# Sorted messages of a graph layer: buckets rounded up to 256 rows in place of 512, each half of a loaded group added by itself

## The chip, the cores and the metric

One Trainium2 chip, one of its cores. The metric is the device time of one execution in microseconds. DVE is VectorE, PE is TensorE, ACT is ScalarE, POOL is GpSimd, SP is the engine that issues most transfers. An engine's name with a q behind it (DVEq) is the engine's sequencer: it reads the instructions, works on registers and branches, and hands the rest to the engine.

## The reference, cut to what matters

6250 nodes with 128 features, 106250 edges sorted by `dst`. Three graph convolutions come first, then a layer norm, and then the layer that the change touches:

```python
h = x @ W_in2f
Wij = ssp(f_ij @ W_f1 + b_f1) @ W_f2 + b_f2
Wij = Wij * rcut_ij[:, None]
x_ij = h[idx_j] * Wij                                # idx_j is dst of the graph
agg = jax.ops.segment_sum(x_ij, idx_i, num_segments=n_atoms)   # idx_i is src, not sorted
out = ssp(agg @ W_o1 + b_o1) @ W_o2 + b_o2
```

The sum runs over `src`, and the edges stand in the order of `dst`. So the messages `x_ij` have to be brought into another order before they are summed.

## The kernel before, in words

Edges go through the program in 208 groups (`GROUPS`) of 512 (`GROUP`), each group as 4 tiles (`TILES`) of 128 rows. Three convolutions with tables of nodes take the first two thirds of the time. The last layer has four stages of its own:

- **Routing** (L1420 to L1529). The nodes are cut into 49 buckets (`NB`) of 128 nodes each. DVE counts the edges of each bucket by `src`, rounds each count up to whole groups of 512 rows (L1442, L1443), and adds these up to where each bucket starts. A mask (L1470), a product on PE (L948) and L1473 make `node_base`: for each of the `SORTED` = 258 groups the first node of its bucket. Then 104 steps on DVE, PE, ACT and POOL find each edge's row in the sorted order. In each of the steps ACT issues one transfer of zeros (L706) into a group of the table `sorted_messages`, so that rows that no message fills are zero.
- **Filter** (L1531). For each group the messages are made, and POOL scatters them into `sorted_messages`, a row of 129 words for each message (L532); the last word is the node's place in its bucket.
- **Adding up the sorted groups** (L1562 to L1588), the stage of this case. SP loads group g (L454) into one of 6 places (`SLOTS`). DVE builds a one-hot matrix of 128 x 4 x 128 words from the last words of the rows (L1567, written to one of two places in `M`). PE multiplies each of the 4 tiles of rows with its 4 one-hot tiles and sums them in one 128 x 128 tile of `PX` (L1021; each product is two instructions in the trace, so 8 for a group). DVE reads the group's first node from `node_base` into a register (L1575) and adds the tile to 128 columns of `agg` from there (L1580).
- **Output** (L1590 on): two products with a softplus between them, a norm, and the store.

What sets the order in the stage: each engine goes through its own program in order and waits on semaphores. DVE's step g builds the one-hot matrix of group g once the group has landed and the products of g - 2 are done (L1564 to L1570), and then adds group g - 2 (`add_sorted`), which waits for its products (`s_seg1`) and for the add before it (`s_acc1`). PE's step g waits for the one-hot matrix of g and for the add of g - 3 (L1017 to L1019). Six steps are written out with constants for g; then a loop of 42 turns with six steps each follows, in which g comes from a register; then two adds alone.

Of the kernel before, what the change touches and what calls it, by code (L numbers as in the profile page):

```python
# [20 lines left out]
F32 = mybir.dt.float32  # L21
BF16 = mybir.dt.bfloat16
I32 = mybir.dt.int32
ALU = mybir.AluOpType
ACT = mybir.ActivationFunctionType

P = 128
NODES, EDGES, D, H, RBF, LAYERS = 6250, 106250, 128, 256, 20, 3
TILES = 4
GROUP = TILES * P  # L30
UNROLL = 4
GROUPS = -(-EDGES // (GROUP * UNROLL)) * UNROLL
# [4 lines left out]
CHUNK = 512  # L37
# [3 lines left out]
NB = -(-NODES // P)  # L41
STEP = 8
STEPS = GROUPS * TILES // STEP
CLEARS = STEPS
TAIL = CLEARS - NB
PER_CHUNK = STEPS // CHUNKS
SLOTS = 6
SORTED = -(-(GROUPS + NB) // SLOTS) * SLOTS
assert CLEARS >= NB + SORTED - GROUPS
SPARE = SORTED + NB  # L50
ROW = D + 1
LOG2 = float(np.log(2.0))
EPS = 1e-5
# [4 lines left out]
def build(nc, xT, xN, src, dst, rcut, fT, phi_w1, phi_b1, phi_w2, phi_b2, psi_w1, psi_b1, psi_w2,  # L58
          psi_b2, psi_b2_last, proj_w, proj_b, w_in2f, w_f1, b_f1, w_f2, b_f2, w_o1, b_o1, w_o2, b_o2, out):
    ctx = ExitStack()  # L60
    with ctx:
# [6 lines left out]
        def sem(name):  # L68
            return ctx.enter_context(nc.semaphore(name))
# [3 lines left out]
        A3_d = [nc.dram_tensor(f"A_table{l}", [NPAD * 3, H], BF16, kind="Internal").ap() for l in range(LAYERS)]  # L73
        hf3_d = nc.dram_tensor("filter_table", [NPAD * 3, D], BF16, kind="Internal").ap()
        hf_edge_d = nc.dram_tensor("filter_rows_by_edge", [EDGE_TILES * P, D], F32, kind="Internal").ap()
        sorted_d = nc.dram_tensor("sorted_messages", [(SPARE + NB) * GROUP, ROW], F32, kind="Internal").ap()


        w1 = sb("w1", [P, LAYERS, 2 * H])
# [21 lines left out]
        ones = sb("ones", [P, P])  # L101
# [27 lines left out]
        M = sb("M", [P, 2, TILES * H])  # L129
        S = sb("S", [P, 3, P])  # L130

        agg = sb("agg", [P, 3, NPAD])
# [38 lines left out]
        def part(n, dt=F32):  # L171

            at = taken[0]
            taken[0] += n
            assert taken[0] <= 2 * NPAD
            words = zone[:, at:at + n]
            return words if dt == F32 else words.bitcast(dt)
# [10 lines left out]
        groups_b, ends, ends2, starts, full = part(NB), part(NB), part(NB), part(NB), part(NB)  # L188
        groups_i = part(NB, I32)
        zero_list_f = part(CLEARS)  # L190
        col_end = part(1)
# [6 lines left out]
        rcut_t = part(TABLE)  # L198
        loc_f = part(GROUPS * TILES)
        place_i = part(GROUPS * TILES, I32)  # L200
        iota_t = part(SORTED)
        zero_rows = part(ROW)
        zero_list = part(CLEARS, I32)
        node_base = part(SORTED, I32)
        ends_last = [ends, ends2][(NB - 1).bit_length() % 2 - 1]

        rows = G[:, :, 0:TILES * ROW].rearrange("p u (t w) -> p u t w", w=ROW)
        sorted_rows = G[:, :, :].rearrange("p u w -> p (u w)")[:, 0:SLOTS * TILES * ROW].rearrange(
            "p (u t w) -> p u t w", u=SLOTS, w=ROW)
        hot128 = M[:, :, 0:TILES * P].rearrange("p s (t n) -> p s t n", n=P)  # L210

        PX = ps("PX", [P, 4, 512])
# [79 lines left out]
        s_tb = sem("group_buckets")  # L292
# [7 lines left out]
        s_clear = sem("gaps_cleared")  # L300
# [11 lines left out]
        s_row = [sem(f"sorted_in{i}") for i in range(SLOTS)]  # L312
        s_hot128 = sem("bucket_nodes_hot")
        s_seg1 = sem("x_ij_summed")
        s_acc1 = sem("agg1_added")
        s_o1 = sem("o1_ready")
        s_oa = sem("o_act_step")
# [158 lines left out]
        def _(pool):  # L476
# [17 lines left out]
                               base=-1, pattern=[[1, P]], channel_multiplier=-1).then_inc(s_pool0, 1)  # L494
            pool.affine_select(out=not_below[:, :], in_=not_below[:, :], compare_op=ALU.is_ge, fill=0.0,
                               base=0, pattern=[[-1, P]], channel_multiplier=1).then_inc(s_pool0, 1)
            pool.affine_select(out=ident[:, :], in_=ident[:, :], compare_op=ALU.not_equal, fill=1.0,
                               base=0, pattern=[[-1, P]], channel_multiplier=1).then_inc(s_pool0, 1)
# [38 lines left out]
            for l in range(LAYERS):  # L537
# [5 lines left out]
                with pool.If(any_outside(pool)):  # L543
# [3 lines left out]
                    with pool.Fori(0, EDGE_TILES, 1) as t:  # L547
# [4 lines left out]
                            out=far_B, out_offset=None, in_=B_d[l][:, :],  # L552
# [13 lines left out]
            with pool.Fori(0, CHUNKS, 1) as k:  # L566
                pool.wait_ge(s_z, (LAYERS - 1) * CHUNKS + k + 1)
                pool.tensor_copy(agg[:, 0, chunk(k)], zeros[:, 0:1].to_broadcast([P, CHUNK])).then_inc(s_zero, 1)
            pool.iota(iota_t, pattern=[[1, SORTED]], base=0, channel_multiplier=0,
                      allow_small_or_imprecise_dtypes=True).then_inc(s_zero, 1)  # L570
            pool.memset(zero_rows, 0.0).then_inc(s_zero, 1)

# [33 lines left out]
        def _(act):  # L606
# [88 lines left out]
            def copies_of_chunk(k, first=False):  # L695
                act.wait_ge(s_x1p, k + 1)
                act.activation(m_b, PX[:, 0, :], ACT.Copy).then_inc(s_x1T, 1)
                for n in range(PER_CHUNK):
                    at = k * PER_CHUNK + n
                    act.wait_ge(s_pre, at + 1)  # L700
                    if not (first and n < 2):
                        act.wait_ge(s_mul, at - 1)
                    act.activation(prefix[:, n % 2, :], PX[:, 3, 0:NB], ACT.Copy).then_inc(s_ps, 1)

                    to = act.value_load(zero_list[0:1, bass.ds(at, 1)], min_val=0, max_val=SPARE + NB - 1)
                    act.dma_start(sorted_d[bass.ds(to * GROUP, GROUP), :].rearrange("(t p) w -> p t w", p=P),  # L706
                                  zero_rows.unsqueeze(1).to_broadcast([P, TILES, ROW])).then_inc(s_clear, 16)

            copies_of_chunk(0, first=True)
            with act.Fori(1, CHUNKS, 1) as k:  # L710
# [66 lines left out]
        def _(pe):  # L777
# [167 lines left out]
            pe.matmul(PX[:, 3, 0:NB], first_row[:, :], starts, start=True, stop=True, skip_group_check=True)  # L945
            pe.matmul(PX[0:NB, 2, 0:1], ends_last, first_row[:, 0:1], start=True, stop=True).then_inc(s_run, 1)
            pe.wait_ge(s_mask, 1)
            pe.matmul(PX[:, 2, 0:SORTED], ones[0:NB, :], M[0:NB, 0, 0:SORTED], start=True, stop=True).then_inc(s_tb, 1)  # L948

            def sort_step(n, s):  # L950
                pe.wait_ge(s_ob, n + 1)
# [62 lines left out]
            def sum_sorted(i, u):  # L1014

                g = i * SLOTS + u
                pe.wait_ge(s_hot128, g + 1)  # L1017
                if not (isinstance(g, int) and g < 3):
                    pe.wait_ge(s_acc1, g - 2)  # L1019
                for j in range(TILES):  # L1020
                    mm = pe.matmul(PX[:, u % 3, 0:P], sorted_rows[:, u, j, 0:D], hot128[:, u % 2, j, :],  # L1021
                                   start=(j == 0), stop=(j == TILES - 1))
                mm.then_inc(s_seg1, 1)

            for u in range(SLOTS):
# [32 lines left out]
        def _(dve):  # L1058
# [364 lines left out]
            def after(ins):  # L1423

                steps[0] += 1
                ins.then_inc(s_rt, 1)
                dve.wait_ge(s_rt, steps[0])
# [11 lines left out]
                                  accum_out=many[:, b:b + 1]).then_inc(s_cnt, 1)  # L1439
                dve.wait_ge(s_cnt, b + 1)  # L1440
            dve.wait_ge(s_tot, 1)
            after(dve.tensor_scalar(groups_i, PX[:, 0, 0:NB], float(GROUP - 1), None, ALU.add))  # L1442
            after(dve.tensor_scalar(groups_i, groups_i, 9, None, ALU.arith_shift_right))  # L1443
            after(dve.tensor_copy(groups_b, groups_i))

            summed, d, pair = groups_b, 1, [ends, ends2]
            while d < NB:
# [2 lines left out]
                summed, d, pair = pair[0], 2 * d, pair[::-1]  # L1450
            assert summed is ends_last
            after(dve.tensor_tensor(out=starts, in0=summed, in1=groups_b, op=ALU.subtract))
            after(dve.tensor_scalar(starts, starts, float(GROUP), None, ALU.mult))
            dve.tensor_scalar(full, groups_b, 1.0, None, ALU.min).then_inc(s_start, 1)
            dve.wait_ge(s_start, 1)

# [10 lines left out]

            dve.wait_ge(s_run, 1)
            after(dve.tensor_copy(col_end[0:NB, :], PX[0:NB, 2, 0:1]))
            dve.tensor_scalar(M[0:NB, 0, 0:SORTED], iota_t[0:NB, :], col_end[0:NB, :], None,  # L1470
                              ALU.is_ge).then_inc(s_mask, 1)
            dve.wait_ge(s_tb, 1)
            after(dve.tensor_scalar(node_base[0:1, :], PX[0:1, 2, 0:SORTED], float(P), None, ALU.mult))  # L1473


            by_step = bucket_f.rearrange("p (s t) -> p s t", t=STEP)
# [95 lines left out]
                    add_sorted(g - 2, (u - 2) % 3)  # L1572

            def add_sorted(g, s):
                b = dve.value_load(node_base[0:1, bass.ds(g, 1)], min_val=0, max_val=NB * P)  # L1575
                dve.wait_ge(s_seg1, g + 1)
                if not (isinstance(g, int) and g < 1):
                    dve.wait_ge(s_acc1, g)
                window = agg[:, 0, bass.ds(b, P)]
                dve.tensor_tensor(out=window, in0=window, in1=PX[:, s, 0:P], op=ALU.add).then_inc(s_acc1, 1)  # L1580

            for u in range(SLOTS):
                sorted_step(0, u, behind=u >= 2)
# [84 lines left out]
```

## Time and profile before

| | |
|---|---|
| median of 3 runs | 5432.06 us (5429.17 to 5433.97) |
| the profiled execution | 5430.2 us |
| its span, first to last instruction | 5428.4 us |
| mean granted PE clock | 0.814 of 2.4 GHz |
| busy share of the span | PE 79%, POOL 64%, DVE 61%, ACT 37% |
| routing, from the table of node bases to the last step | 3730 to 3950 us |
| filter and scatter | 3950 to 5037 us |
| adding up the sorted groups, DVE's first one-hot to PE's first product of the output | 5040.08 to 5337.45 us |
| output | 5337 to 5428 us |

In this profile a start time is counted from the span's start. A row of an engine gives when the engine's own work ran; a row of DVEq gives the sequencer's work for it. Where the sequencer is late, the engine's idle time is put down to "issue": it waited for nothing that the profile shows.

### The profile page before, as it was taken

What the parts mean: (1) busy time and instruction counts of PE and PEld (TensorE: products, weight loads), DVE (VectorE), ACT (ScalarE), POOL (GpSimd) and SP (SyncE); (2) the same over time, 40 slices, a digit from 0 to 9 for tenths busy, and PEclk for the clock granted to TensorE, in tenths of its full rate; (3) what the DMA queues carried; (4) which work ended last, traced back from release to release, by engine and by line L of the source; (5) the groups of instructions that cost most, each with busy time, mean ns of one, the idle gap of its engine ahead of it and who ended that gap; (6) DMA issues with size and microseconds to landing.
All of it is one profiled execution on the core that took longest, in us unless ns stands there. A gap on an engine that the chain in (4) does not pass through costs nothing.

```text
span 5428.4 us, 101923 instructions
## 1 busy us (share of the span) xinstructions
PE 4268.3 (79%) x22674; PEld 2606.0 (48%) x22674; DVE 3284.3 (61%) x10722; ACT 2008.5 (37%) x3274; POOL 3450.5 (64%) x3610
## 2 busy tenths in 40 slices
PE   4777777777787778787877777882578889999896
PEld 1555555543444444443444444452555555566784
DVE  5555555568555555556555555568866666666677
ACT  2444444432333333332333333320155555555001
POOL 4777777743777777755777777732567777777000
PEclk9999999999888888888888888895566665555997
DMA  5444444423444444434444444422622222222783
GB/s 196 118 118 118 117 118 118 117 82 118 118 118 118 117 118 118 118 96 134 118 117 118 117 118 118 117 70 60 161 73 66 65 66 66 66 66 64 208 232 92
DMA packets 528414, 604.31 MB, mean 111 GB/s; under 512 B 103305, under 2 KB 430378, under 8 KB 528254
## 3 DMA queue, kind: packets, MB, share of 16 engines
q0 software_dynamic: 146432, 382.32, 23.8%
q1 hardware_dynamic: 327038, 194.16, 12.6%
q10 hardware_dynamic: 54912, 27.48, 2.1%
q8 instruction: 10, 0.16, 0.0%
q14 instruction: 22, 0.18, 0.0%
HBM read 461.80 MB, written 141.86 MB: 111 GB/s over the span
## 4 chain that ended last, share of the span: by engine, by line
POOL 44%; issue 33%; PE 8%; DVE 7%; DMA 3%; DVEq 2%; ACT 1%; POOLq 1%; ACTq 0%; SPq 0%
POOL G L529 37%; POOL sorted_messages L532 5%; DMA sorted_messages<-G,idx 3%; PE PX L1021 2%; DVE M L1567 1%; PE PX L938 1%; PE PX L1000 1%; POOL A3st L510 1%; DVE agg L1438 1%; DVE agg L1410 1%; DVE inv L1298 1%; DVEq L1575 1%; DVE G L1547 1%; DVE hot L1221 1%; PE PX L856 1%
## 5 line engine op out<-in xcount | busy, mean ns | idle before, releaser
L529 POOL DMA_INDIRECT G<-B_table,idx x2496 | 2362.2, 946 | 769.8 <-issue 758.8
L1249 DVE TENSOR_TENSOR M<-PX,G 128x1024 f32<-128x1024 f32 x624 | 764.0, 1224 | 1471.6 <-DMA G<-B_table,idx 1469.1
L819 PE MATMUL PO<-M,hot 128*42 128x256 f32 x4992 | 1485.0, 451 | 0.0
L639 ACT ACTIVATE M<-M 128x1024 f32<-128x1024 f32 x624 | 659.4, 1057 | 1621.7 <-DVE M L1249 1621.7
L532 POOL DMA_INDIRECT sorted_messages<-G,idx x832 | 814.0, 978 | 272.2 <-issue 218.2
L810 PE MATMUL PT<-ident_b,hot 128*126 128x128 bf16 x3332 | 401.3, 250 | 733.2 <-DVE hot L1221 726.6
L819 PEld LDWEIGHTS PO<-M,hot 128*42 128x42 f32 x4992 | 621.9, 135 | 527.9 <-issue 224.4
L1221 DVE TENSOR_SCALAR hot<-iota,dst_f 128x126 bf16<-128x126 bf16 x3336 | 812.5, 274 | 5.7
L623 ACT ACTIVATE hotT<-PT 126x512 bf16<-126x512 bf16 x833 | 497.3, 597 | 742.3 <-PE PT L810 742.3
L810 PEld LDWEIGHTS PT<-ident_b,hot 128*126 128x126 bf16 x3332 | 298.9, 156 | 922.8 <-DVE hot L1221 778.6
L1220 DVE TENSOR_SCALAR hot<-iota,dst_f 128x42 f32<-128x42 f32 x2504 | 632.3, 259 | 0.0
L844 PE MATMUL PX<-A,hotT 126*128 126x256 bf16 x2496 | 426.8, 299 | 25.1 <-DMA A<-A_table 23.0
L832 PE MATMUL PO<-ident,S 128*128 128x42 f32 x2912 | 426.1, 283 | 10.0 <-ACT S L630 10.0
L832 PEld LDWEIGHTS PO<-ident,S 128*128 128x128 f32 x2912 | 384.0, 196 | 13.2 <-ACT S L630 13.2
L1000 PEld LDWEIGHTS PX<-wf,agg 128*128 128x128 f32 x1664 | 372.1, 308 | 16.3
L938 PE MATMUL PX<-agg,wf 20*128 20x512 f32 x418 | 371.6, 983 | 8.6 <-DMA agg<-in_fT 8.6
L1000 PE MATMUL PX<-wf,agg 128*128 128x128 f32 x1664 | 365.3, 394 | 0.0
L844 PEld LDWEIGHTS PX<-A,hotT 126*128 126x128 bf16 x2496 | 207.9, 104 | 303.9 <-issue 228.3
L1021 PE MATMUL PX<-M,G 128*128 128x128 f32 x2064 | 280.1, 289 | 34.5 <-DVE M L1567 34.5
L1021 PEld LDWEIGHTS PX<-M,G 128*128 128x128 f32 x2064 | 251.4, 192 | 63.3 <-issue 49.3
L510 POOL TENSOR_TENSOR A3st<-M,A3st 128x512 bf16<-128x512 f32 x78 | 90.2, 1156 | 259.6 <-DVE A3st L1208 259.6
L630 ACT ACTIVATE S<-PO 42x256 f32<-42x256 f32 (+1 forms) x624 | 247.4, 396 | 20.8 <-PE PO L824 11.0
(198 smaller groups left out, 4140.9 us busy)
## 6 DMA issues: line engine op xcount, KB each, us to landing
G<-sorted_messages SPq DMA_DIRECT2D x258, 258.0 KB, 3.3
G<-B_table,idx POOLq DMA_INDIRECT x2496
A<-A_table SPq DMA_DIRECT2D x624, 63.0 KB
A_table<-A3st SPq DMA_DIRECT2D x78, 384.0 KB, 2.5
sorted_messages<-agg ACTq DMA_DIRECT2D x104, 258.0 KB, 4.0
B_table<-M SPq DMA_DIRECT2D x78, 256.0 KB, 2.4
sorted_messages<-G,idx POOLq DMA_INDIRECT x832
agg<-in_fT SPq DMA_DIRECT2D x209, 40.0 KB
```

Source lines behind the costliest of these rows:

```text
L529: pool.indirect_dma_start(out=G[:, u, j * H:(j + 1) * H], out_offset=None, in_=B_d[l][:, :], in_offset=at).then_inc(s_G[u], 16)
L532: pool.indirect_dma_start(out=sorted_d[:, :], out_offset=at, in_=rows[:, u, j, :], in_offset=None).then_inc(s_G[u], 16)
L639: act.activation(M[:, u % 2, :], M[:, u % 2, :], ACT.Relu).then_inc(s_M, 1)
L810: mm = pe.transpose(PTb[s][0:WIN3, j * P:(j + 1) * P], hot3[:, s, j, :], ident_b[:, :])
L819: mm = pe.matmul(PO[0:WIN, s, 0:H], hot[:, u4, j, :], M[:, s, j * H:(j + 1) * H], start=(j == 0), stop=(j == TILES - 1))
L832: mm = pe.matmul(PO[:, s, 3 * P + h * WIN:3 * P + (h + 1) * WIN], S[:, h, :], ident[:, 0:WIN], start=True, stop=True)
L844: mm = pe.matmul(PX[:, 2 * (u % 2) + j // 2, (j % 2) * H:(j % 2 + 1) * H], hotT[:, u % 2, j * P:(j + 1) * P], A3[:, u, :], start=True, sto ...
L1000: mm = pe.matmul(PX[:, 2 + u % 2, j * D:(j + 1) * D], sp_b[:, u % 2, j * P:(j + 1) * P], wf2[:, :], start=False, stop=True, skip_group_che ...
L1021: mm = pe.matmul(PX[:, u % 3, 0:P], sorted_rows[:, u, j, 0:D], hot128[:, u % 2, j, :], start=(j == 0), stop=(j == TILES - 1))
L1220: dve.tensor_scalar(hot[:, u4, j, :], iota1[:, :], col, None, ALU.is_equal)
L1221: last = dve.tensor_scalar(hot3[:, s, j, :], iota3[:, :], col, None, ALU.is_equal)
L1249: dve.tensor_tensor(out=M[:, u % 2, :], in0=PX[:, 2 * (u % 2):2 * (u % 2) + 2, :].rearrange("p b f -> p (b f)"), in1=G[:, u, :], op=ALU.ad ...
```

## The change

A bucket's count is rounded up to a whole number of halves of 256 rows (`HALF`). The table is still loaded and multiplied in groups of 512 rows, now two halves each, and the halves of a group may belong to two buckets. `SORTED`, the number of loaded groups, goes from 258 to 234, and `HALVES` is 468. PE sums tiles 0 and 1 of a group in one 128 x 128 tile of `PX` and tiles 2 and 3 in the one beside it. DVE reads two bases for each group and makes two adds; the second waits for the first by a semaphore of its own (`s_half`), since both may write the same columns. The loop of the stage has 38 turns where it had 42. The transfers of zeros cover 256 rows each; there are still 104.

```diff
-SORTED = -(-(GROUPS + NB) // SLOTS) * SLOTS
-assert CLEARS >= NB + SORTED - GROUPS
-SPARE = SORTED + NB
+HALF = GROUP // 2
+SORTED = -(-(2 * GROUPS + NB) // (2 * SLOTS)) * SLOTS
+HALVES = 2 * SORTED
+assert CLEARS >= NB + HALVES - 2 * GROUPS
+assert HALVES <= CHUNK
+SPARE = HALVES + NB
...
-                    act.dma_start(sorted_d[bass.ds(to * GROUP, GROUP), :].rearrange("(t p) w -> p t w", p=P),
-                                  zero_rows.unsqueeze(1).to_broadcast([P, TILES, ROW])).then_inc(s_clear, 16)
+                    act.dma_start(sorted_d[bass.ds(to * HALF, HALF), :].rearrange("(t p) w -> p t w", p=P),
+                                  zero_rows.unsqueeze(1).to_broadcast([P, TILES // 2, ROW])).then_inc(s_clear, 16)
...
-            pe.matmul(PX[:, 2, 0:SORTED], ones[0:NB, :], M[0:NB, 0, 0:SORTED], start=True, stop=True).then_inc(s_tb, 1)
+            pe.matmul(PX[:, 2, 0:HALVES], ones[0:NB, :], M[0:NB, 0, 0:HALVES], start=True, stop=True).then_inc(s_tb, 1)
...
                 for j in range(TILES):
-                    mm = pe.matmul(PX[:, u % 3, 0:P], sorted_rows[:, u, j, 0:D], hot128[:, u % 2, j, :],
-                                   start=(j == 0), stop=(j == TILES - 1))
+                    half = j // 2
+                    mm = pe.matmul(PX[:, u % 3, half * P:(half + 1) * P], sorted_rows[:, u, j, 0:D],
+                                   hot128[:, u % 2, j, :], start=(j % 2 == 0), stop=(j % 2 == 1))
...
-            after(dve.tensor_scalar(groups_i, PX[:, 0, 0:NB], float(GROUP - 1), None, ALU.add))
-            after(dve.tensor_scalar(groups_i, groups_i, 9, None, ALU.arith_shift_right))
+            after(dve.tensor_scalar(groups_i, PX[:, 0, 0:NB], float(HALF - 1), None, ALU.add))
+            after(dve.tensor_scalar(groups_i, groups_i, 8, None, ALU.arith_shift_right))
...
             def add_sorted(g, s):
-                b = dve.value_load(node_base[0:1, bass.ds(g, 1)], min_val=0, max_val=NB * P)
+                b = [dve.value_load(node_base[0:1, bass.ds(2 * g + half, 1)], min_val=0, max_val=NB * P)
+                     for half in range(2)]
                 dve.wait_ge(s_seg1, g + 1)
                 if not (isinstance(g, int) and g < 1):
                     dve.wait_ge(s_acc1, g)
-                window = agg[:, 0, bass.ds(b, P)]
-                dve.tensor_tensor(out=window, in0=window, in1=PX[:, s, 0:P], op=ALU.add).then_inc(s_acc1, 1)
+                first, second = (agg[:, 0, bass.ds(b[half], P)] for half in range(2))
+                dve.tensor_tensor(out=first, in0=first, in1=PX[:, s, 0:P], op=ALU.add).then_inc(s_half, 1)
+                dve.wait_ge(s_half, g + 1)
+                dve.tensor_tensor(out=second, in0=second, in1=PX[:, s, P:2 * P], op=ALU.add).then_inc(s_acc1, 1)
```

What it makes of the order shows on DVE at two places. The first is one step of the loop of the stage (the step of the third place, u = 2). TENSOR_LOAD brings the base into a register, ISA and REGISTER_ALU are the sequencer's work on registers, M is the one-hot matrix, and agg<-agg,PX is the add. Before:

```order
L1566 REGISTER_ALU [waits sorted_in2]
L1567 TENSOR_TENSOR M<-agg,G 128x512 [waits x_ij_summed]
L1575 ISA
L1575 TENSOR_LOAD agg
L1575 ISA x2
L1580 ISA [waits agg1_added,x_ij_summed]
L1580 TENSOR_TENSOR agg<-agg,PX 128x128
```

And the same step with the change:

```order
L1571 REGISTER_ALU [waits sorted_in2]
L1572 TENSOR_TENSOR M<-agg,G 128x512 [waits x_ij_summed]
L1580 ISA
L1580 TENSOR_LOAD agg
L1580 ISA x3
L1580 TENSOR_LOAD agg
L1580 ISA x2
L1586 ISA [waits agg1_added,x_ij_summed]
L1586 TENSOR_TENSOR agg<-agg,PX 128x128
L1588 ISA [waits first_half_added]
L1588 TENSOR_TENSOR agg<-agg,PX 128x128
```

The seven rows become eleven: a second address, load and check stand between the first load and the first add, and behind the first add a register operation waits for it before the second add. All of it stands ahead of the next step's one-hot matrix.

The second place is the first add behind the loop, where g is a constant. Before:

```order
L1575 TENSOR_LOAD agg
L1575 ISA x2
L1580 ISA [waits agg1_added,x_ij_summed]
L1580 TENSOR_TENSOR agg<-agg,PX 128x128
L1575 TENSOR_LOAD agg
```

And with the change:

```order
L1580 TENSOR_LOAD agg
L1580 ISA x2
L1580 TENSOR_LOAD agg
L1580 ISA x2
L1586 ISA [waits agg1_added,x_ij_summed]
L1586 TENSOR_TENSOR agg<-agg,PX 128x128
L1588 ISA [waits first_half_added]
L1588 TENSOR_TENSOR agg<-agg,PX 128x128
```

Here the second load needs no row for its address; the rest is as in the loop.

## Rows read from the trace of the kernel before

**Rows 1.** Busy time by stretch: PE, PEld, DVE, ACT, POOL; PE clock; DMA share, GB/s.

```profile
5040.90:5044.60 3.70, 3.68 (x17) 3.70 (x18) 1.67 (x3) 0.00 (x0) 0.00 (x0) 0.50 0.92 253
5060.00:5320.00 260.00, 246.01 (x1825) 220.51 (x1824) 205.94 (x457) 0.00 (x0) 0.00 (x0) 1.00 0.89 232
```

**Rows 2.** Groups of instructions from 5060 to 5320 us: busy us, mean ns, idle before.

```profile
L1567 DVE TENSOR_TENSOR M<-agg,G 128x512 f32<-128x512 f32 x229 | 156.9, 685 | 11.8 <-issue 11.8
L1580 DVE TENSOR_TENSOR agg<-agg,PX 128x128 f32 x228 | 65.5, 287 | 42.3 <-issue 24.1 <-PE PX L1021 15.0
```

**Rows 3.** Chain of waits, one step of the loop: start us, us, what.

```profile
5188.40 0.07 DVE agg L1580
...
5188.54 0.06 DVEq L1575
5188.61 0.33 DVE M L1567
...
5188.97 0.19 DVEq L1575
...
5189.20 0.02 DVEq L1575
...
5189.27 0.02 DVEq L1578
...
5189.34 0.05 DVEq L1580
...
5189.43 0.08 DVE agg L1580
```

**Rows 4.** Instructions of L1575, 5060 to 5320 us: ns min/median/max, first and last start.

```profile
L1575 DVEq TENSOR_LOAD <-agg x228: 298/301/326, 5060.6 to 5319.8; - x114
```

**Rows 5.** Timeline of DVE over one turn of the loop: start us, us, what.

```profile
5186.42 0.68 DVE L1567 TENSOR_TENSOR M<-agg,G 128x512 f32<-128x512 f32 x1
5187.35 0.29 DVE L1580 TENSOR_TENSOR agg<-agg,PX 128x128 f32 x1 [0.25 <-PE PX L1021]
...
5191.53 0.29 DVE L1580 TENSOR_TENSOR agg<-agg,PX 128x128 f32 x1 [0.17 <-issue]
5192.12 0.69 DVE L1567 TENSOR_TENSOR M<-agg,G 128x512 f32<-128x512 f32 x1 [0.31 <-issue]
5193.07 0.29 DVE L1580 TENSOR_TENSOR agg<-agg,PX 128x128 f32 x1 [0.25 <-issue]
5193.27 0.68 DVE L1567 TENSOR_TENSOR M<-agg,G 128x512 f32<-128x512 f32 x1
```

**Rows 6.** Instructions of L1263, and DVE's idle time before them (us, times).

```profile
L1263 DVEq FUSED_REGOPS  x22: 69/72/75, 3606.1 to 5401.6; - x22
...
  DVE st L1260: 3.4, 22
```

**Rows 7.** Timeline at the stage's start and end.

```profile
5040.08 1.52 DVE L1567 TENSOR_TENSOR M<-agg,G 128x512 f32<-128x512 f32 x2 [15.57 <-DMA G<-sorted_messages]
...
5044.78 0.69 DVE L1567 TENSOR_TENSOR M<-agg,G 128x512 f32<-128x512 f32 x1 [0.64 <-PE PX L1021]
...
5047.92 0.69 DVE L1567 TENSOR_TENSOR M<-agg,G 128x512 f32<-128x512 f32 x1
...
5336.28 0.29 DVE L1580 TENSOR_TENSOR agg<-agg,PX 128x128 f32 x1 [0.69 <-DVE agg L1580]
5337.11 0.29 DVE L1580 TENSOR_TENSOR agg<-agg,PX 128x128 f32 x1 [0.55 <-DVE agg L1580]
...
5337.45 1.13 PE L1033 MATMUL PX<-agg,wo 128*128 128x512 f32 x2 [1.09 <-DVE agg L1580]
```

**Rows 8.** Timeline of PE in the routing.

```profile
3731.18 1.22 PE L948 MATMUL PX<-M,ones 49*128 49x258 f32 x2 [0.78 <-DVE M L1470]
```

**Rows 9.** Transfers of L706, issue to landing.

```profile
DMA to landing us min/median/max: 2.7/4.0/5.9
```

More of the change, by code:

```diff
@@ L75, in build @@
         hf_edge_d = nc.dram_tensor("filter_rows_by_edge", [EDGE_TILES * P, D], F32, kind="Internal").ap()
-        sorted_d = nc.dram_tensor("sorted_messages", [(SPARE + NB) * GROUP, ROW], F32, kind="Internal").ap()
+        sorted_d = nc.dram_tensor("sorted_messages", [(SPARE + NB) * HALF, ROW], F32, kind="Internal").ap()
         w1 = sb("w1", [P, LAYERS, 2 * H])
@@ L200, in build @@
         place_i = part(GROUPS * TILES, I32)
-        iota_t = part(SORTED)
+        iota_t = part(HALVES)
         zero_rows = part(ROW)
         zero_list = part(CLEARS, I32)
-        node_base = part(SORTED, I32)
+        node_base = part(HALVES, I32)
         ends_last = [ends, ends2][(NB - 1).bit_length() % 2 - 1]
@@ L314, in build @@
         s_seg1 = sem("x_ij_summed")
+        s_half = sem("first_half_added")
         s_acc1 = sem("agg1_added")
@@ L568, in _ @@
                 pool.tensor_copy(agg[:, 0, chunk(k)], zeros[:, 0:1].to_broadcast([P, CHUNK])).then_inc(s_zero, 1)
-            pool.iota(iota_t, pattern=[[1, SORTED]], base=0, channel_multiplier=0,
+            pool.iota(iota_t, pattern=[[1, HALVES]], base=0, channel_multiplier=0,
                       allow_small_or_imprecise_dtypes=True).then_inc(s_zero, 1)
@@ L1452, in _ @@
             after(dve.tensor_tensor(out=starts, in0=summed, in1=groups_b, op=ALU.subtract))
-            after(dve.tensor_scalar(starts, starts, float(GROUP), None, ALU.mult))
+            after(dve.tensor_scalar(starts, starts, float(HALF), None, ALU.mult))
             dve.tensor_scalar(full, groups_b, 1.0, None, ALU.min).then_inc(s_start, 1)
@@ L1469, in _ @@
             after(dve.tensor_copy(col_end[0:NB, :], PX[0:NB, 2, 0:1]))
-            dve.tensor_scalar(M[0:NB, 0, 0:SORTED], iota_t[0:NB, :], col_end[0:NB, :], None,
+            dve.tensor_scalar(M[0:NB, 0, 0:HALVES], iota_t[0:NB, :], col_end[0:NB, :], None,
                               ALU.is_ge).then_inc(s_mask, 1)
             dve.wait_ge(s_tb, 1)
-            after(dve.tensor_scalar(node_base[0:1, :], PX[0:1, 2, 0:SORTED], float(P), None, ALU.mult))
+            after(dve.tensor_scalar(node_base[0:1, :], PX[0:1, 2, 0:HALVES], float(P), None, ALU.mult))
             by_step = bucket_f.rearrange("p (s t) -> p s t", t=STEP)
```

## The prediction

> **What bounds the stage now.** Nearly all of the change lies in the stage that adds up the sorted groups, so its rows come first. It runs from DVE's first one-hot matrix at 5040.08 us to PE's first product of the output at 5337.45 us [rows 7]: 297.4 us for 258 groups. In between, a turn of the loop (six groups) takes 5193.27 - 5186.42 = 6.85 us [rows 5], or 1.14 us a group.
>
> The busy times leave two engines close to the bound. PE is busy for 246 of 260 us, DVE for 206 of them, and the transfers take 0.89 of the 16 engines' time [rows 1]. By these shares one would say PE. The chain of waits tells more. Within a step it never goes to PE or to a transfer: from one add (5188.40) to the next (5189.43) are 1.03 us, written as 1.04 below, and they are DVE's sequencer's [rows 3]. The one-hot matrix is handed over 0.2 us after the add starts. Then the sequencer reads the base into a register (0.30 us, [rows 4]), reworks it (the piece of 0.19 us), checks it, goes through two waits and an address, and only then hands over the add: 0.82 us after the start of the one-hot matrix. The matrix takes 0.685 us [rows 2], and DVE is idle from its end to the add, an idle time that the profile puts down mostly to "issue". So the register work is hidden behind the one-hot matrix but for its last 0.15 us. PE's pace (8 products at 0.135 us, 1.08 us a group [rows 1]) is nearly the same, so a saving on DVE alone would give little, while anything added to DVE's sequencer is paid in full.
>
> A turn is 6 x 1.04 = 6.24 us and 0.6 more. At the branch 0.59 us pass from an add to the next matrix in place of 0.2, and then 0.95 to the add in place of 0.82 [rows 5], 0.5 us in all; the other 0.1 is a wait for PE a step later (the row at 5187.35 [rows 5]).
>
> **The second base.** The change puts a second address, load, rework and check between the first load and the first add. In the chain the same pieces take from 5188.54 to 5189.27 [rows 3]: 0.73 us. They stand one behind the other in the sequencer's program, and in the chain it works them off in that order. Nothing covers them: the one-hot matrix ends before the first add is handed over already. Bounds: below, the 0.30 us of the load alone [rows 4], if the rest ran inside the first base's; above, the 0.83 us between the last two adds of the kernel [rows 7], which are a load, its rework and check, and an add's two waits. I take 0.73, the row of the same pieces at the same place.
>
> **The second add.** It waits for the first through a register operation that the sequencer must do. The first add takes 0.287 us [rows 2]. Behind a wait of the same shape (L1263 waits for DVE's own L1260 with a register operation) DVE is idle for 3.4 / 22 = 0.155 us, 0.07 of it that operation [rows 6]; the add's own is 0.05 [rows 3]. So 0.287 + 0.155 - 0.02 = 0.42 us from the first add to the second. Bounds: below 0.2 us, the distance from an add to a matrix that does not wait for it [rows 3]; above 0.44. I take 0.42.
>
> On the price of such a wait the Trainium skill speaks otherwise. "VectorE: DVE Perf Modes", section "The DRAIN you can't avoid", says that a semaphore between two DVE instructions costs nothing beyond the pipe's flush. By that the two adds would stand 0.29 us apart, 0.13 less than by the rows, 0.13 x 234 = 30 us less in the sum. Rows 6 go against it where the waiting instruction's address comes from a register.
>
> **The sum.** A step takes 1.04 + 0.73 + 0.42 = 2.19 us. Nobody is late next: PE needs 1.08 us a group at the granted clock of 1.00 and 3.70 / 17 x 8 = 1.74 us at 0.50, its level of 1.2 GHz, where it begins the stage [rows 1]. Both lie under 2.19, so PE's clock, which may well fall as PE waits half of the time, costs nothing here. The transfers have twice the time. A turn is then 6 x 2.19 + 0.5 = 13.64 us (the wait for PE goes), and 38 turns are 518.3 us.
>
> The six steps ahead of the loop take 7.84 us (5040.08 to 5047.92 [rows 7]). Four adds in them grow by the second add and by a load without address work: 0.73 less the address piece and its gap, about 0.65, and 0.42, so 4 x 1.07 = 4.3. Of that 0.7 is covered by the wait for PE at 5044.78 (0.64 of idle time, [rows 7]): 11.4 us. What stands behind the loop is 297.4 - 7.84 - 42 x 6.85 = 1.9 us and grows by 2 x 1.07: 4.0 us. The stage: 11.4 + 518.3 + 4.0 = 533.7 us, 236.3 more than now. The 24 groups fewer are in it: at the old pace they alone would give 24 x 1.14 = 27 us back.
>
> **The other edits.** The product with 468 columns in place of 258 goes from 1.22 us [rows 8] to at most 1.22 x 468 / 258 = 2.2, and the mask and the bases beside it are shorter and grow in the same way, some 0.3 together; all stand in one chain: +1.2 us. Half as large transfers of zeros: ACT issues as many, at the same cost, and nothing waits for them but POOL at the stage's end. That wait is worth at most what one takes to land, 4.0 us in the middle [rows 9], and the filter's first loads wait for the table of filters stored then too; I take 0, and keep a gain of up to 2 us. POOL's scatter writes as many rows of the same size: 0.
>
> In all +237.5 us. The profiled execution took 5430.2 us, 1.8 more than its span; it would take 5668. The median of the runs stands 1.9 us above it: 5669.6 us.
>
> With the loads at 0.65 and the second add at 0.33 a step is 2.02 us, the turns 38 x 12.62 = 479.6, and the total 40 us lower. With 0.83 and 0.44 a step is 2.31, a turn 14.36, and the total 28 us higher. So 5630 to 5698 is the forecast's own range.
>
> **Rivals.**
> - *The second load runs beside the first* or under the matrix, and only the second add is paid. A step is 1.04 + 0.42 = 1.46 us if PE stays at 2.4 GHz: 38 x (6 x 1.46 + 0.5) = 352 us and 11 around it, 66 more than now, 5499 us. If PE falls to 1.2 GHz its 1.74 us bind: 234 x 1.74 + 10 = 417, 5553 us. For it speaks that the load begins while DVE works on the matrix; against, that the next add of the chain starts only when the whole row of pieces is through, and that in the new order the second load stands behind the rework of the first. 6%. The Trainium skill has a rule for it: "Advanced Engine Details and Errata", section "Sequencer Loop", says that other engine instructions can be read and queued while the sequencer executes control work. The trace shows no add queued that way, since an add needs the register.
> - *Faster.* The place is the pace of PE and of the transfers: were a group's time theirs, the 24 groups fewer would save 27 us, and 5405 us would come out. It decides only if all that DVE does for a group stays under 1.08 us. The engine's work alone is 0.685 + 2 x 0.287 = 1.26 us [rows 2], above that without a sequencer. 2%.
> - *More than the pieces:* the loop's body grows by four rows a step, and if the branch or a fetch behind it costs more than now (0.5 us a turn), each further microsecond a turn is 38 us: 5708 us and more. 5%.
>
> **How the numbers follow.** The forecast has 87%; 0.2% of the time, 11 us, is what a measurement of this kernel can tell from no change. All cases but the second lie far above that: slower 0.97, faster 0.02, the same 0.01. The range leaves out the first and the second rival and some of the third: 5625 to 5702.
>
> **What would show it.** In the changed kernel's chain the stage must be DVE's sequencer's, with two loads of 0.30 us one behind the other between a matrix and its first add (some 1.55 us apart), the second add 0.42 us behind the first, and matrices 2.19 us apart; the stage would last some 534 us, PE busy for half of it or, at 1.2 GHz, for three quarters. It would be wrong if an add waited for PE, if the matrix stood closer than 2 us to the next, or if a turn showed over 1 us at its branch. Before 5037 us all should stand as it is within 2 us.

## The result, and the profile after

The changed kernel takes 5674.15 us (median of 4 runs, 5672.2 to 5674.89), the kernel before 5432.73 us beside it (4 runs, 5429.17 to 5433.97): a ratio of 1.0444, 95% interval 1.0427 to 1.046. The forecast was 5669.6 us. The profiled execution took 5672.2 us, with a span of 5670.4 us.

Three stretches show where the 242 us come from. The first two fences are busy times by stretch, with the columns of [rows 1]; the first holds the stage of the sorted groups and the output behind it in the changed kernel:

```profile
5041.40:5575.40 534.00, 376.71 (x1873) 320.97 (x1873) 279.20 (x702) 0.00 (x0) 0.00 (x0) 0.75 0.45 115
5575.36:5670.40 95.04, 43.70 (x130) 27.23 (x130) 69.95 (x191) 26.84 (x41) 0.00 (x0) 0.61 0.12 34
```

and the second the output in the kernel before:

```profile
5337.45:5428.40 90.95, 41.10 (x130) 25.30 (x130) 69.94 (x191) 26.83 (x41) 0.00 (x0) 0.66 0.13 35
```

The stage grew from 297.4 us [rows 7] to 533.9, by 236.5. The output grew from 90.95 us to 95.04, by 4.1. The stage begins 1.35 us later (5041.43 in place of 5040.08). These three make up the 242 us. In the stage PE's busy time rose to 376.71 us at a mean granted clock of 0.75, and yet PE is idle for 157 us: the busy share of a slow engine is no bound. The start and the end of the stage in the timeline of the changed kernel:

```profile
5041.43 0.69 DVE L1572 TENSOR_TENSOR M<-agg,G 128x512 f32<-128x512 f32 x1 [15.52 <-DMA G<-sorted_messages]
...
5575.02 0.29 DVE L1588 TENSOR_TENSOR agg<-agg,PX 128x128 f32 x1
5575.36 2.07 PE L1038 MATMUL PX<-agg,wo 128*128 128x512 f32 x2 [3.45 <-DVE agg L1588]
```

The chain of waits of the changed kernel, from a second add over the next matrix to the second add of the next step (start us, us, what):

```profile
5191.35 0.06 DVE agg L1588
5191.41 0.07 issue
5191.48 0.08 DVEq L1580
5191.56 0.34 DVE M L1572
...
5191.94 0.19 DVEq L1580
...
5192.32 0.31 DVEq L1580
5192.63 0.04 issue
5192.67 0.19 DVEq L1580
...
5193.03 0.05 DVEq L1586
5193.08 0.05 issue
5193.13 0.30 DVE agg L1586
5193.46 0.05 DVEq L1588
5193.51 0.05 issue
5193.56 0.08 DVE agg L1588
```

Read it against [rows 3]. From second add to second add are 5193.56 - 5191.35 = 2.21 us in place of 1.03. The matrix still starts 0.2 us behind the last add, but the first add comes 1.57 us behind the matrix, where it was 0.82. What stands in between is the sequencer's (DVEq): the second load of 0.31 us, its rework of 0.19, the check, the waits and the address. The second add is handed over 0.43 us behind the first. Neither PE nor a transfer stands in the chain.

In the kernel before PE had a part in it. The step of [rows 3] has none of PE, but in nearly every turn of six steps the chain goes over PE's products once, behind the branch, for 2.3 of the turn's 6.85 us (start us, us, what):

```profile
5186.10 2.30 PE PX L1021 x16
```

From 5060 to 5320 us that is 33% of the chain before; from 5060 to 5560 us of the changed kernel it is nothing.

The groups of instructions between 5060 and 5560 us say the same in sums (busy us, mean ns, idle before); the last line is the row of the register loads (ns min/median/max):

```profile
L1572 DVE TENSOR_TENSOR M<-agg,G 128x512 f32<-128x512 f32 x220 | 150.9, 686 | 7.7 <-issue 7.7
L1586 DVE TENSOR_TENSOR agg<-agg,PX 128x128 f32 x220 | 63.4, 288 | 200.5 <-issue 192.3 <-PE PX L1026 8.2
L1588 DVE TENSOR_TENSOR agg<-agg,PX 128x128 f32 x219 | 62.8, 287 | 30.3
...
L1580 DVEq TENSOR_LOAD <-agg x439: 299/302/315, 5060.1 to 5558.8; - x147
```

Each operation of the engine costs what it did [rows 2, 4]. New is the idle time ahead of the first add, 200.5 us for 220 adds, and 192.3 of it is "issue": a time in which the engine waits for nothing that a busy share would show. For PE it is 8.2 us in 500, ahead of 9 of the adds. These adds were not late: one of them starts at 5065.36 us, 2.22 us behind the add of the step before, the usual distance.

### The profile page after: what moved, and what is told of

Read it like the earlier page. It is cut to its first block, busy times and chain, and to the rows that moved or that the text cites. A ratio compares the mean times of both kernels' runs of the same rounds, so it can differ in the third digit from the quotient of the medians.

```text
span 5670.4 us, 102553 instructions
## 1 busy us (share of the span) xinstructions
PE 4353.1 (77%) x22482; PEld 2670.1 (47%) x22482; DVE 3331.6 (59%) x10908; ACT 2008.5 (35%) x3274; POOL 3449.0 (61%) x3610
## 4 chain that ended last, share of the span: by engine, by line
POOL 42%; issue 33%; DVE 9%; DVEq 5%; PE 5%; DMA 3%; POOLq 1%; ACT 1%; ACTq 0%; SPq 0%
POOL G L533 35%; POOL sorted_messages L536 5%; DVEq L1580 4%; DMA sorted_messages<-G,idx 3%; DVE M L1572 1%; DVE agg L1586 1%; PE PX L942 1%; POOL A3st L514 1%; DVE agg L1443 1%; DVE agg L1415 1%; PE PX L1004 1%; DVE G L1552 1%; DVE inv L1303 1%; DVE hot L1226 1%; PE PX L860 1%
## 5 line engine op out<-in xcount | busy, mean ns | idle before, releaser
L1026 PE MATMUL PX<-M,G 128*128 128x128 f32 x1872 | 376.7, 364 | 172.1 <-DVE M L1572 162.0
L1026 PEld LDWEIGHTS PX<-M,G 128*128 128x128 f32 x1872 | 320.9, 259 | 227.9 <-DVE M L1572 126.6
```

The source lines that it names most:

```text
L1026: mm = pe.matmul(PX[:, u % 3, half * P:(half + 1) * P], sorted_rows[:, u, j, 0:D], hot128[:, u % 2, j, :], start=(j % 2 == 0), stop=(j % 2 ...
```

## The experiments

All times are of the whole kernel; "stage" is the stretch from the first one-hot matrix to the first output product, "step" the median distance of two matrices, "turn" six steps with the branch. The kernel before took 5439.95 us beside the first four, 5432.32 us (13 runs, 5427.84 to 5437.1) beside the next four, and 5437.72 us beside the last three. The first four and the last three have one run each.

**A third base: what a load with all its pieces costs.** One more load into a register, added as zero to the first base:

```diff
+                b[0] = b[0] + 0 * dve.value_load(node_base[0:1, bass.ds(2 * g, 1)], min_val=0, max_val=NB * P)
```

> The changed kernel with a third, unused base loaded for each group (no address work of its own). Theory (the loads run one behind the other in DVE's sequencer and nothing covers them): 0.65 us more a step, 2.22 to 2.87 us, 234 x 0.65 = 152 us more, about 5826 us. Rival (a load runs beside the one ahead or under the one-hot matrix): 5674 us as the changed kernel.

It took 5817.75 us. The stage is 681.6 us, 147.7 more, or 0.63 us a group; a step is 2.84. The whole row of pieces is paid again, at the expected 0.65 or so. In the stretch from 5150 to 5250 us PE had a granted clock of 0.50, the level of 1.2 GHz, in place of 0.76 in the changed kernel, and still was not what a step waited for.

**One base for both halves: what the second base costs.** The second half is added at the first one's place:

```diff
-                b = [dve.value_load(node_base[0:1, bass.ds(2 * g + half, 1)], min_val=0, max_val=NB * P)
-                     for half in range(2)]
+                b = [dve.value_load(node_base[0:1, bass.ds(2 * g, 1)], min_val=0, max_val=NB * P)] * 2
```

> The changed kernel with one base read for each group; the second half is added at the first half's base, so sums of a half that belongs to the next bucket go to the wrong nodes. Theory: the second address, load and check (0.73 us) go, and the second add needs no address work (0.09 less): a step of 1.40 us, the stage about 349 us and the whole 5489 us if TensorE's pace stays out of it; if TensorE falls to 1.2 GHz and binds with its 1.74 us a group, 417 and 5557 us. Rival (the second add and not the load is what costs): above 5600 us.

It took 5478.72 us; the stage is 341.5 us. Its timeline over one step:

```profile
5188.43 0.68 DVE L1572 TENSOR_TENSOR M<-agg,G 128x512 f32<-128x512 f32 x1
5189.25 0.29 DVE L1585 TENSOR_TENSOR agg<-agg,PX 128x128 f32 x1
5189.57 0.29 DVE L1587 TENSOR_TENSOR agg<-agg,PX 128x128 f32 x1
5189.78 0.69 DVE L1572 TENSOR_TENSOR M<-agg,G 128x512 f32<-128x512 f32 x1
```

The first add is back at 0.82 us behind the matrix, the place it had in [rows 3]. A step is 1.36 us, 0.85 less: 0.75 ahead of the first add, and 0.1 between the two adds (0.32 apart in place of 0.43). The 0.1 is the second address's operation with its gap, 0.05 and 0.05 in the chain above, which the one shared address spares. PE was granted 1.00 from 5150 to 5250 us, so that the half-way rival, in which PE falls to 1.2 GHz and binds, did not arise.

**One add: what the second add costs.**

```diff
-                dve.tensor_tensor(out=first, in0=first, in1=PX[:, s, 0:P], op=ALU.add).then_inc(s_half, 1)
-                dve.wait_ge(s_half, g + 1)
-                dve.tensor_tensor(out=second, in0=second, in1=PX[:, s, P:2 * P], op=ALU.add).then_inc(s_acc1, 1)
+                dve.tensor_tensor(out=first, in0=first, in1=PX[:, s, 0:P], op=ALU.add).then_inc(s_acc1, 1)
```

> The changed kernel without its second add; both bases are still read, and the sums of the second halves are left out. Theory: 0.43 us less a step, 2.22 to 1.79, the stage about 440 us, the whole 5580 us. Rival (DVE's engine time and not the sequencer sets the step): 0.29 or less a step, 5606 us or more.

It took 5579.44 us; stage 440.1 us, 93.8 less, or 0.40 us a group, against 0.43 expected. Within the turn a step is 0.44 us shorter (1.77 in place of 2.21); the branch takes some of it back.

**Two adds, no wait between them.** The first goes to agg, the second to another tile, so neither has to wait for the other:

```diff
-                first, second = (agg[:, 0, bass.ds(b[half], P)] for half in range(2))
-                dve.tensor_tensor(out=first, in0=first, in1=PX[:, s, 0:P], op=ALU.add).then_inc(s_half, 1)
-                dve.wait_ge(s_half, g + 1)
+                first, second = agg[:, 0, bass.ds(b[0], P)], hT[:, bass.ds(b[1], P)]
+                dve.tensor_tensor(out=first, in0=first, in1=PX[:, s, 0:P], op=ALU.add)
```

> The changed kernel with the second add into another array (hT), so that it needs no wait for the first; the sums of the second halves don't reach the output. Theory by the rows of before: the second add then starts 0.2 us behind the first in place of 0.43, 0.22 us less a step, the stage 482 us, the whole 5623 us. By the Trainium skill's rule that a semaphore between two DVE instructions costs nothing extra (VectorE: DVE Perf Modes, The DRAIN you can't avoid) it stays at 5674 us.

It took 5601.3 us; the stage is 463.7 us, 70.2 less, 0.30 us a group, more than the 0.22 expected. Its timeline, and below it four pieces of its chain of waits at the same place:

```profile
5190.40 0.29 DVE L1586 TENSOR_TENSOR agg<-agg,PX 128x128 f32 x1 [0.82 <-issue]
5190.60 0.28 DVE L1587 TENSOR_TENSOR hT<-hT,PX 128x128 f32 x1
5190.80 0.69 DVE L1572 TENSOR_TENSOR M<-agg,G 128x512 f32<-128x512 f32 x1
```

```profile
5190.40 0.08 DVE agg L1586
...
5190.56 0.04 DVEq L1571
5190.60 0.15 DVE hT L1587
...
5190.79 0.30 DVEq L1580
```

The second add starts 0.20 us behind the first in place of 0.43. The other 0.07 us come between the matrix and the next first add, 1.915 - 0.40 = 1.51 us in place of 1.57. The chain shows where they come from: the sequencer's operation for the next matrix (5190.56) comes ahead of the second add (5190.60), and the next load begins at the matrix's start (5190.79 and 5190.80), where in the changed kernel it begins 0.04 us behind it. With the wait the sequencer takes up the second add's address only at 5193.46, 0.33 us behind the first add (5193.13), and starts all that follows later. One thing besides the wait differs: the second add writes another tile.

**One load for both bases.** A single load instruction brings the two neighbouring words:

```diff
-                b = [dve.value_load(node_base[0:1, bass.ds(2 * g + half, 1)], min_val=0, max_val=NB * P)
-                     for half in range(2)]
+                _, b = nc.values_load_multi_w_load_instructions(
+                    node_base[0:1, bass.ds(2 * g, 2)], engines=[mybir.EngineType.DVE], min_val=0, max_val=NB * P)
```

> The changed kernel with both bases read by one load of two words into two registers; all else, the rework and the check of each base too, stays. Theory: one load (0.30), the gap behind it and one address (0.10) less, 0.43 us a step, 2.22 to 1.79 us; the stage about 440 us, the whole 5576 us. Rival (a load of two words takes as long as two loads): 5650 us or more.

It took 5627.52 us (5622.76 to 5630.99), a ratio of 1.0356 (1.0339 to 1.0373), stage 490.3 us: 43.6 less than the changed kernel's 533.9 and not the some 94 expected. The row of its load:

```profile
L1580 DVEq TENSOR_LOAD <-agg x234: 520/523/543, 5047.3 to 5532.4; - x117
```

Two words in one load take 0.52 us, against 0.30 for one. I had priced it at 0.30, and 0.22 x 234 = 51 us is the miss.

**The same without the run-time check**, which the code may leave out since the table holds 0 to NB * P by the way it is made:

```diff
-                    node_base[0:1, bass.ds(2 * g, 2)], engines=[mybir.EngineType.DVE], min_val=0, max_val=NB * P)
+                    node_base[0:1, bass.ds(2 * g, 2)], engines=[mybir.EngineType.DVE], min_val=0, max_val=NB * P,
+                    skip_runtime_bounds_check_because="the table counts whole buckets, so it holds 0 to NB * P")
```

> As the kernel with one load of two words, and without the run-time check of the bases' bounds, which takes the rework (0.19) and the assertion (0.02) of each with it. Theory: a step of about 1.25 us, the stage about 314 us and the whole 5454 us, still slower than before by 22, since the second add and its wait (0.43) are left. If TensorE falls to 1.2 GHz and binds: 5557 us. Rival (the sequencer was not the bound): as the kernel with the check.

It took 5490.69 us (5487.55 to 5493.83), 1.0107 (1.0091 to 1.0124); stage 351.0, step 1.41. The check and the rework for it cost 490.3 - 351.0 = 139.3 us, 0.60 us a step of two bases, 0.06 more than expected. The total misses by 37 us, 0.16 us a step: the same 0.22 us of the load, less these 0.06. PE had a granted clock of 1.00 from 5150 to 5250 us, so the case of 1.2 GHz did not arise.

**Two loads, each without the check**, to part the check from the load:

```diff
-                b = [dve.value_load(node_base[0:1, bass.ds(2 * g + half, 1)], min_val=0, max_val=NB * P)
+                b = [nc.values_load_multi_w_load_instructions(
+                         node_base[0:1, bass.ds(2 * g + half, 1)], engines=[mybir.EngineType.DVE],
+                         min_val=0, max_val=NB * P,
+                         skip_runtime_bounds_check_because="the table holds 0 to NB * P")[1][0]
```

> The changed kernel, both bases read by loads of their own, without the run-time check of the bounds. It parts the price of the check from that of the loads. Theory from the runs so far (a load of two words took 0.52 us, of one 0.30, an address 0.10): 0.22 us more a step than with one load of two words, 1.41 to 1.63 us, the stage about 403 us, the whole 5542 us. The check would then cost 2.21 - 1.63 = 0.58 us of a step, the second load itself 0.4. Rival (the loads themselves are most of the price): above 5600 us.

It took 5550.73 us; stage 409.9, step 1.66. Against the changed kernel's 2.21 the two checks are 0.55 us, 0.27 each: nearly as much as a load itself.

**The kernel before without the check.** If the sequencer is the bound there too, the cure needs no halves:

```diff
-                b = dve.value_load(node_base[0:1, bass.ds(g, 1)], min_val=0, max_val=NB * P)
+                _, (b,) = nc.values_load_multi_w_load_instructions(
+                    node_base[0:1, bass.ds(g, 1)], engines=[mybir.EngineType.DVE], min_val=0, max_val=NB * P,
+                    skip_runtime_bounds_check_because="the table counts whole buckets, so it holds 0 to NB * P")
```

> The kernel before (258 groups of 512 rows, one add), its base read without the run-time check. Theory: the add is handed over within the one-hot matrix's time, DVE needs 0.83 us a group, and the next bound takes over: TensorE at 1.05 us or the transfers at 0.89 x 1.14 = 1.02 us. The stage 273 to 290 us, the whole 5408 to 5425 us. Rival (TensorE's pace was the bound before): 5432 us.

It took 5400.56 us (5397.68 to 5402.53), a ratio to the kernel before of 0.9938 (0.9922 to 0.9955): faster than both. The stage is 265.1 us for 258 groups, a turn 6.08 us in place of 6.85. This is below the forecast of 273 to 290 for the stage and 5408 to 5425 in all, since PE came down to 1.02 us a group and not to 1.05. Busy times of a stretch, and the matrix's wait in it (us in total, times, longest):

```profile
5150.00:5250.00 100.00, 97.47 (x791) 91.74 (x790) 88.95 (x198) 0.00 (x0) 0.00 (x0) 1.00 0.98 261
...
DVE M L1567 <- PE PX L1021: 9.6, 33, 0.3
```

Now DVE waits for PE, the branch's 0.5 us are hidden in it, and the transfers' share is 0.98.

**Are the transfers a bound there?** The same kernel, but each load brings half the rows:

```diff
-                    sp.dma_start(sorted_rows[:, u, :, :], sorted_d[bass.ds(g * GROUP, GROUP), :].rearrange(
+                    sp.dma_start(sorted_rows[:, u, 0:2, :], sorted_d[bass.ds(g * GROUP, GROUP // 2), :].rearrange(
```

> The kernel before with its base read unchecked, and each load brings 256 of a group's 512 rows; the other rows stay what they were, so the sums are others. Theory (the transfers bind at a share of 0.98): the stage falls from 265 us by 5 us or more, to TensorE's own pace. Rival (TensorE binds at 1.02 us a group, its waits between groups included): the stage stays within 3 us of 265.

It took 5407.5 us, stage 264.8 and turn 6.08, the same as in the run above; the total is longer since the stage begins 5.4 us later. From 5150 to 5250 us:

```profile
5150.00:5250.00 100.00, 97.46 (x790) 91.74 (x789) 89.25 (x199) 0.00 (x0) 0.00 (x0) 1.00 0.53 130
```

With the transfers' share down to 0.53 nothing moves: the bound is not a transfer, and PE, busy for 97.46 of 100 us, is what is left.

**The kernel before with 234 groups**, which is what the fewer groups are worth by themselves:

```diff
-SORTED = -(-(GROUPS + NB) // SLOTS) * SLOTS
+SORTED = 234
```

> The kernel before with 234 groups of one add in place of 258; the last groups are left out of the sums. It shows what the smaller number of groups is worth alone. Theory: 24 x 1.14 = 27 us less, the stage 270 us, the whole 5405 us. Rival (the transfers' start and the end of the stage give it back): above 5420 us.

It took 5410.93 us beside 5437.72, 26.8 less; the stage is 270.1, 27.3 less, the turn as before, 6.85. The sum had 24 x 1.14 = 27.

**Halves, with all that was found put together:** the unchecked load of both bases, the second halves into a sum of their own that needs no wait, and POOL adding the two sums before the output:

```diff
+                pool.tensor_copy(hT[:, chunk(k)], zeros[:, 0:1].to_broadcast([P, CHUNK]))
...
+            pool.wait_ge(s_acc1, SORTED)
+            with pool.Fori(0, CHUNKS, 1) as k:
+                pool.tensor_tensor(out=agg[:, 0, chunk(k)], in0=agg[:, 0, chunk(k)], in1=hT[:, chunk(k)],
+                                   op=ALU.add).then_inc(s_both, 1)
...
+                pe.wait_ge(s_both, k + 1)
...
+                first, second = agg[:, 0, bass.ds(b[0], P)], hT[:, bass.ds(b[1], P)]
+                dve.tensor_tensor(out=first, in0=first, in1=PX[:, s, 0:P], op=ALU.add)
```

> 234 groups of two halves; both bases by one load without the check; the first halves are added to agg, the second halves to a second array (hT, zeroed by GpSimd in the layer before), so that no add waits for the one ahead of it; GpSimd adds the two arrays chunk by chunk ahead of the output's first product. Theory: DVE needs about 1.03 us a step, TensorE 1.05, the transfers 1.02: the stage 250 to 265 us, some 3 us for the sum of the arrays, the whole 5385 to 5405 us, below both kernels. If TensorE's pace or the transfers' do worse than that: 5410 to 5432 us.

It took 5428.3 us (10 runs, 5425.74 to 5431.51), a ratio of 0.9993 (0.9983 to 1.0003): no different from the kernel before, and 28 us behind the kernel of one base without the check. One step in the chain:

```profile
5188.69 0.53 DVEq L1586
5189.22 0.07 DVE M L1578
...
5189.43 0.07 DVE agg L1593
...
5189.63 0.14 DVE hT L1594
5189.81 0.52 DVEq L1586
```

This step is 1.11 us. A turn is 7.24, 0.58 more than six of these; about 0.5 are the branch again, and the rest is an add that waits for PE, over which the chain goes once a turn as in the kernel before. The load is 0.52 of the 1.11, and DVE is busy for 91.6 of 100 us. The stage takes 287.4 us where 250 to 265 and some 3 for the sum of the arrays were expected, and the output 95.0 in place of 91.0. The total lies in the range that was kept for a slower PE, but by luck: PE's granted clock was 1.00 here, and what the forecast had too small is DVE's step and the branch.

## Why the prediction was right, and where it missed

**The bound (right).** The step is DVE's sequencer's in the changed kernel and its variants: taking the second base away gives 0.85 us a step, taking the check away 0.55, neither of which alters a busy time of DVE's engine. "Within a step it never goes to PE" holds for the step that was read, and not for the turn, as the 33% above show: the kernel before stood nearly at both bounds, and what was added to the sequencer took PE out of the chain. The kernel before without its check comes down to PE's pace in the whole turn, 1.02 us a group; halving its transfers changed nothing, so PE and not a transfer is the next bound.

**The second base (right, and tested).** Forecast 0.73; the first add came 1.57 us behind the matrix in place of 0.82, and without the second base 0.82 again. The piece taken from [rows 3] was the right one because the sequencer works its program off in order: the rival in which the second load runs beside the first would have given 5499 or 5553 us. The Trainium skill, "Advanced Engine Details and Errata", section "Sequencer Loop", says that other engine instructions can be read and queued while control work runs. Here the pieces in question are control work themselves, and the add behind them takes its address from their register: in no run does a first add start before its last base is loaded. What does run beside the engine is the register work: the load starts 0.16 us behind the start of the matrix behind a branch (5189.24 and 5189.40 in the chain), and is over before the matrix is.

**The second add (right in size; the wait's part taken too small).** Forecast 0.42 behind the first; measured 0.43, and 0.44 within the turn, 0.40 over the stage, when it was taken away. What I expected of the wait alone, 0.22, was 0.30: I had priced only the distance between the adds, and not that the sequencer stands still there and starts all that follows later. The Trainium skill, "VectorE: DVE Perf Modes", section "The DRAIN you can't avoid", has the semaphore cost nothing extra; by that the two adds were put 0.29 apart. Measured are 0.32 where both share an address, 0.43 where the second has its own, and 0.20 with no wait. So the measurement goes against it here: the semaphore and what it holds back cost 70 us of 5674. The adds with no wait write two different tiles; what that does by itself was not tried.

**The turn and the stage (right in sum; two small errors cancel).** Forecast 13.64 and 533.7 us, measured 13.65 and 533.9:

```profile
5189.24 0.69 DVE L1572 TENSOR_TENSOR M<-agg,G 128x512 f32<-128x512 f32 x1 [0.21 <-issue]
5190.93 0.29 DVE L1586 TENSOR_TENSOR agg<-agg,PX 128x128 f32 x1 [0.99 <-issue]
...
5202.41 0.29 DVE L1588 TENSOR_TENSOR agg<-agg,PX 128x128 f32 x1
5202.90 0.69 DVE L1572 TENSOR_TENSOR M<-agg,G 128x512 f32<-128x512 f32 x1 [0.21 <-issue]
```

The two matrices stand behind a branch each, 13.66 us apart. A step within the turn is 2.21 us and not 2.19, which is 0.12 us a turn more. The branch costs less than the 0.5 taken from [rows 5]: from the last add to the matrix are 0.49 us in place of the 0.20 of other steps (5202.41 to 5202.90), and from the matrix to the first add 1.69 in place of 1.58 (5189.24 to 5190.93), 0.4 in all. Each is 4 us or so of the stage, with opposite signs; that the turn agrees to 0.01 us is luck. Why the branch is cheaper with the longer body is open; with one add it costs 0.6.

**PE's clock (right in the stage, missed behind it).** "PE's clock costs nothing here" holds for the stage: even at 0.50 with three loads it was not waited for. But the sum had no term for the output, and the output took 4.1 us more. PE enters it at a lower clock: the first 20 us have a granted clock of 0.67 in place of 0.78, the first pair of products takes 2.07 us in place of 1.13 [rows 7], and the second pair 2.05 in place of 1.10 (the second row is the kernel before):

```profile
5575.36:5595.36 20.00, 13.07 (x34) 6.87 (x35) 12.04 (x26) 7.79 (x12) 0.00 (x0) 0.67 0.00 0
5579.08 2.05 PE L1038 MATMUL PX<-agg,wo 128*128 128x512 f32 x2 [1.66 <-DVE G L1602]
```

```profile
5340.24 1.10 PE L1033 MATMUL PX<-agg,wo 128*128 128x512 f32 x2 [1.66 <-DVE G L1594]
```

Both pairs are waited for, and DVE's product with `inv` (L1613) first starts 8.47 us into the output in place of 6.57: 1.9 of the 4.1 us. The other 2.2 are not PE's. They come in the loop of the output, whose turns take DVE 5.22 us in place of 5.02, 11 times:

```profile
5604.74 0.68 DVE L1613 TENSOR_TENSOR G<-inv,PX 128x512 f32<-128x512 f32 x1
...
5609.96 0.68 DVE L1613 TENSOR_TENSOR G<-inv,PX 128x512 f32<-128x512 f32 x1
```

The other runs part the two in the same way. With three loads, with one load of two words and with one add, both pairs are slow but the turns take 5.0 us: the output takes 92.7 to 92.9 us. Where only the second pair is slow (one base; one load of two words without the check) it takes 91.7 and 91.9. With no wait both pairs are slow and the turns take 5.22: 95.2. With two loads without the check 95.2 us come out at turns of 5.02, with 2.4 us more behind the loop. The 0.2 us a turn stand at DVE's branch and ahead of L1607, with the same instructions as before; what makes them is open.

**The routing (the size right, its place in the total luck).** +1.2 us forecast. The product with 468 columns took 1.93 us in place of 1.22 [rows 8] (2.2 was the most allowed), the mask 0.46 in place of 0.35, the whole from the copy ahead of the mask to the end of the bases 3.28 us in place of 2.25, 1.0 more. But this does not reach the stage. POOL's first scatter in the changed kernel and in the kernel before:

```profile
3971.01 1.06 POOL L536 DMA_INDIRECT sorted_messages<-G,idx  x1 [16.34 <-DVE G L1555]
```

```profile
3966.92 1.06 POOL L532 DMA_INDIRECT sorted_messages<-G,idx  x1 [17.63 <-DVE G L1550]
```

From the start of the routing's product (3735.67 and 3731.18 us) that is 235.34 us in place of 235.74. The stage begins 1.35 us later because this profile reaches that product 4.5 us later, 4.4 of them in code that the change leaves as it was but for two constants, and then takes 2.7 us less from the first scatter to the stage, in code that it does not touch. Such differences are the spread of single profiles: over all runs the product starts at 3731 to 3738 us, and the stretch from the first scatter to the stage takes 1070 to 1078. The smaller transfers of zeros land in a median of 2.3 us in place of 4.0 [rows 9], and the last of them 219.8 us behind the product's start in place of 221.6. Whether that is what hides the 1.0 us is open.

**The sum.** 237.5 us forecast against the profiled execution's 242.0; the difference is the output's 4.1 us and 0.3 of small terms. The 5630 to 5698 that the sum gave as its own range used 0.65 and 0.33 at its lower end, where the bounds named for the two terms were 0.30 and 0.20; by those the turns alone would lie 148 us lower. Both terms came out at the values taken, so the range was not tried.

## What to carry to other kernels

A loop's fixed cost a step must be compared with the work that larger or finer steps save: the finer rounding removed 24 steps of 1.14 us, and put 1.13 us on each of the other 234 (a turn of six went from 6.85 to 13.65). Where the chain of waits names an engine's sequencer, count register loads, their run-time checks and waits that hold an address back, since none of them is in a busy share; a loaded value that is known to be in bounds need not be checked in an inner loop, which here gave 32 us of 5432 to the kernel before. A price read from a row holds for that form alone: a load of two words took 0.52 us where the row of one word had 0.30.

## What the runs showed of the hardware

- A register load on DVE's sequencer takes 0.30 us for one word and 0.52 us for two words in one instruction.
- The run-time check of a loaded value (0.19 us of rework, 0.02 of the check itself, the rest gaps) costs 0.27 to 0.29 us when nothing covers it, about as much as the load.
- A wait between two adds whose second has an address in a register cost 0.30 us a step (0.23 between the adds, 0.07 behind them), where both adds take 0.29 us; it was measured against two adds into different tiles.
- PE was idle for 157 of 534 us in the stage at a mean granted clock of 0.75, and the output behind it, with the same work, began with two pairs of products at 2.07 and 2.05 us in place of 1.13 and 1.10, which cost it 1.9 us.
